# Attention-value stage with one paired row transfer per group, four buffers, one joint one-hot, and the count per source node moved into it

### What is the reference?

```python
h = (x @ W).reshape(n, H, C)
a_src = (h * att_src).sum(-1)
a_dst = (h * att_dst).sum(-1)
alpha = leaky(a_src[src] + a_dst[dst])
m = segment_max(alpha, dst)                     # per node and head
ex = exp(alpha - m[dst])
out = segment_sum(h[src] * ex / denom[dst], dst)
...
deg = segment_sum(ones, row)                    # edges per source node, layers 1 and 2
```

### What was edited?

In the attention-value stage the two row vectors of a group are stored interleaved in DRAM and come in one transfer of 320 KB, into one of four buffers, issued three groups ahead. VectorE compares both halves in one instruction of 1280 elements. The count per source node is made in this stage: the high one-hot is the one that the stage already has, the low one-hot is made by ScalarE as Relu(1 - (lo - lane)^2), five Squares and one Relu for a group, and TensorE does five more matmuls of 25 columns per group. In the layer 0 loop the two one-hots and the count matmul are gone. The layer 0 sums, the gathers and all that follows are unchanged.

```diff
@@ buffers
+ABUFS = 4
+        BCAST = carve(T12[:, 0:ABUFS * HALF * P].bitcast(BF16), 0, ABUFS, HALF * 2 * P)
+        LOC = ARENA[:, SPAD * 20:SPAD * 21]
+        LOD = carve(spread, 0, HALF, P)
+        LOA = carve(spread, HALF * P, 2, HALF, P)
+        OTB = carve(spread, 4 * HALF * P, 2, HALF * 2 * P)
+        OTP = carve(spread, 4 * HALF * P, 2, HALF, 2, P)
...
@@ sync: rows stored
-            for k, rows in enumerate((ROWB[:, 0], ROWB[:, 1], ROWH)):
-                sp.dma_start(rows_dram[k].rearrange("(g p l) -> p g l", p=P, l=P), rows).then_inc(ev("rows_stored"), 16)
+            pairs = pairs_dram.rearrange("(g p k l) -> p g k l", p=P, k=2, l=P)
+            for k in range(2):
+                sp.dma_start(pairs[:, :, k, :], ROWB[:, k]).then_inc(ev("rows_stored"), 16)
+            sp.dma_start(src_rows_dram.rearrange("(g p l) -> p g l", p=P, l=P), ROWH).then_inc(ev("rows_stored"), 16)
@@ tensor: attention values
-                    pe.wait_ge(ev("a_onehot"), n + 2)
+                    pe.wait_ge(ev("a_onehot"), n + ABUFS)
                     pe.wait_ge(ev("a_picked"), n)
                     pe.wait_ge(ev("a_adas_copied"), n)
...
                     last.then_inc(ev("a_values"), 1)
+                    pe.wait_ge(ev("a_low_onehot"), n)
+                    for k in range(HALF):
+                        last = pe.matmul(bank(7, NT), LOA[:, h, k, :], HIA[:, h, k, :], start=False, stop=False, skip_group_check=True)
+                    last.then_inc(ev("a_counts"), 1)
@@ tensor: layer 0
-                    last = pe.matmul(bank(7, NT), LOA0[:, h, k, :], HIA0[:, h, k, :], start=False, stop=False,
-                                     skip_group_check=True)
@@ scalar
-            def a_rows(i, h):
-
-                act.wait_ge(ev("a_onehot"), i * 2 + h + 1)
-                for k in range(2):
-                    act.dma_start(BCAST[:, h, k, :], rows_dram[k][bass.ds((i * RING + h * HALF) * P, HALF * P)].partition_broadcast(P)
-                                  ).then_inc(ev(f"a_rows_landed{h}"), 16)
...
+            def a_rows(i, b):
+
+                act.wait_ge(ev("a_onehot"), i * ABUFS + b + 1)
+                act.dma_start(BCAST[:, b],
+                              pairs_dram[bass.ds((i * ABUFS + b) * HALF * 2 * P, HALF * 2 * P)].partition_broadcast(P)
+                              ).then_inc(ev(f"a_rows_landed{b}"), 16)
+
+            def a_low(i, b):
+
+                n = i * ABUFS + b
+                act.wait_ge(ev("a_counts"), n + 1)
+                for k in range(HALF):
+                    last = act.activation(LOD[:, k, :], iota[:, :], ACT.Square, bias=LOC[:, bass.ds(n * HALF + k, 1)], scale=-1.0)
+                last.then_inc(ev("a_low_squares"), 1)
+                act.wait_ge(ev("a_low_squares"), n + 1)
+                act.activation(LOA[:, b % 2, :, :], LOD, ACT.Relu, bias=ones[:, 0:1], scale=-1.0).then_inc(ev("a_low_onehot"), 1)
+                act.wait_ge(ev("a_low_onehot"), n + 1)
...
+            for b in range(ABUFS - 1):
+                a_rows(0, b)
+            with act.Fori(0, GROUPS // ABUFS) as i:
+                for b in range(ABUFS):
+                    ahead = b + ABUFS - 1
+                    a_rows(i + ahead // ABUFS, ahead % ABUFS)
+                    a_low(i, b)
+                    a_adas(i, b)
@@ vector
-                v.wait_ge(ev(f"a_rows_landed{h}"), i * 32 + 32)
-                v.wait_ge(ev("a_picked"), n)
-                ts1(OTDST[:, h, :, :].rearrange("p k e -> p (k e)"), BCAST[:, h, 0, :], pcol[:, 0:1], ALU.is_equal)
-                ts1(OTLO[:, h, :, :].rearrange("p k e -> p (k e)"), BCAST[:, h, 1, :], pcol[:, 0:1], ALU.is_equal)
...
+                v.wait_ge(ev(f"a_rows_landed{b}"), i * 16 + 16)
+                v.wait_ge(ev("a_picked"), i * ABUFS + b + 1)
+                v.wait_ge(ev("a_counts"), i * ABUFS + b + 1)
+                ts1(OTB[:, h, :], BCAST[:, b, :], pcol[:, 0:1], ALU.is_equal)
                 tt(HIA[:, h, :, :], iotab[:, 0:NT].unsqueeze(1).broadcast_to([P, HALF, NT]),
...
@@ vector: after the stage
+            v.wait_ge(ev("a_counted"), 1)
+            link(v.tensor_copy(DIS[:, 1, :], bank(7, NT)))
@@ vector: layer 0
-                tt(LOA0[:, h, :, :], iotab[:, :].unsqueeze(1).broadcast_to(column),
-                   LOC[:, bass.ds(at, GROUP)].unsqueeze(2).broadcast_to(column), ALU.is_equal)
-                tt(HIA0[:, h, :, :], iotab[:, 0:NT].unsqueeze(1).broadcast_to([P, GROUP, NT]),
-                   HIC[:, bass.ds(at, GROUP)].unsqueeze(2).broadcast_to([P, GROUP, NT]), ALU.is_equal)
```

More of the change, by code:

```diff
@@ L40 @@
 LRING = LONG * GROUP
-assert GROUPS * GROUP == SLOTS
+assert GROUPS * GROUP == SLOTS and GROUPS % ABUFS == 2
 RING3 = 3 * RING
@@ L89, in gnn_stack @@
         h_dram = nc.dram_tensor("h_dram", (NPAD, D), F32, kind="Internal").ap()
-        rows_dram = [nc.dram_tensor(f"rows_dram{k}", (SPAD * P,), F16 if k == 2 else BF16, kind="Internal").ap() for k in range(3)]
+        pairs_dram = nc.dram_tensor("pairs_dram", (SPAD * 2 * P,), BF16, kind="Internal").ap()
+        src_rows_dram = nc.dram_tensor("src_rows_dram", (SPAD * P,), F16, kind="Internal").ap()
         g_dram = nc.dram_tensor("g_dram", (P, SLOTS, D), F32, kind="Internal").ap()
@@ L128, in gnn_stack @@
         spread = ACCB[:, 0:6 * HALF * P].bitcast(BF16)
-        BCAST = carve(spread, 0, 2, 2, HALF * P)
-        OTLO = carve(spread, 4 * HALF * P, 2, HALF, P)
-        OTDST = carve(spread, 6 * HALF * P, 2, HALF, P)
+        BCAST = carve(T12[:, 0:ABUFS * HALF * P].bitcast(BF16), 0, ABUFS, HALF * 2 * P)
[4 more added lines that the diff above has]
+        OTP = carve(spread, 4 * HALF * P, 2, HALF, 2, P)
         HIA = carve(spread, 8 * HALF * P, 2, HALF, NT)
         PICK = carve(ACCB, 6 * HALF * P, HALF, NT, HEADS)
-        LOA0 = carve(T12[:, 0:HALF * P].bitcast(BF16), 0, 2, HALF, P)
-        HIA0 = carve(T12[:, HALF * P:HALF * P + HALF * NT + 3].bitcast(BF16), 0, 2, HALF, NT)
         VT, AT = carve(T12, 0, SG, HEADS, P), carve(T12, SPAD * 4, SG, HEADS, P)
@@ L181, in gnn_stack @@
         HIC = sb("HIC", [P, SPAD], BF16)
-        LOC = sb("LOC", [P, SPAD], BF16)
         SRC = sb("SRC", [P, SPAD])
@@ L385, in _ @@
                     sp.wait_ge(ev("l1_repeats"), i * RING + (h + 1) * HALF)
-                    sp.dma_start(SRCROWS[:, h, :], rows_dram[2][bass.ds((i * RING + h * HALF) * P, HALF * P)].partition_broadcast(P)
+                    sp.dma_start(SRCROWS[:, h, :], src_rows_dram[bass.ds((i * RING + h * HALF) * P, HALF * P)].partition_broadcast(P)
                                  ).then_inc(ev(f"l1_rows_landed{h}"), 16)
@@ L535, in _ @@
             pe.wait_ge(ev("slots_loaded"), 32)
+            pe.matmul(bank(7, NT), identb[:, :], zerob[:, 0:1].broadcast_to([P, NT]), start=True, stop=False, skip_group_check=True
+                      ).then_inc(ev("l0_cleared"), 1)
+            pe.wait_ge(ev("l0_cleared"), 1)
             with pe.Fori(0, ITER) as i:
@@ L544, in _ @@
                         for part in range(3):
-                            pe.matmul(bank(h)[:, k * NT * HEADS:(k + 1) * NT * HEADS], OTLO[:, h, k, :],
+                            pe.matmul(bank(h)[:, k * NT * HEADS:(k + 1) * NT * HEADS], OTP[:, h, k, 1, :],
                                       ADNB[:, part, :, HEADS:2 * HEADS], start=(part == 0), stop=(part == 2))
                         for part in range(3):
-                            last = pe.matmul(bank(2 + h)[:, k * 8:(k + 1) * 8], OTDST[:, h, k, :],
+                            last = pe.matmul(bank(2 + h)[:, k * 8:(k + 1) * 8], OTP[:, h, k, 0, :],
                                              ADNB[:, part, bass.ds(ts[h * HALF + k], 1), :].rearrange("p a b -> p (a b)"),
@@ L551, in _ @@
                     last.then_inc(ev("a_values"), 1)
+                    pe.wait_ge(ev("a_low_onehot"), n)
+                    for k in range(HALF):
+                        last = pe.matmul(bank(7, NT), LOA[:, h, k, :], HIA[:, h, k, :], start=False, stop=False, skip_group_check=True)
+                    last.then_inc(ev("a_counts"), 1)
+            pe.wait_ge(ev("a_counts"), GROUPS + 2)
+            pe.sem_inc(ev("a_counted"), 1)
             pe.wait_ge(stage_done, STAGE["edge_values"])
@@ L594, in _ @@
             clear_nodes().then_inc(ev("l0_cleared"), 1)
-            pe.matmul(bank(7, NT), identb[:, :], zerob[:, 0:1].broadcast_to([P, NT]), start=True, stop=False, skip_group_check=True
-                      ).then_inc(ev("l0_cleared"), 1)
             pe.wait_ge(ev("l0_cleared"), 2)
@@ L610, in l0_sum @@
                               start=False, stop=False, skip_group_check=True)
-                    pe.matmul(EXTP[:, t, :].rearrange("p a b -> p (a b)"), onehot,
-                              EXF[:, bass.ds(i * LRING + q, 1), :].rearrange("p a b -> p (a b)"),
-                              start=False, stop=False, skip_group_check=True)
-                    last = pe.matmul(bank(7, NT), LOA0[:, h, k, :], HIA0[:, h, k, :], start=False, stop=False,
```

(50 more changed lines are left out.)

### What did one profiled run look like?

How to read it: one execution, slowest core, us unless ns; L and a number is a source line. 1 busy time by engine, 2 the same in 40 slices (tenths; PEclk the granted TensorE clock), 3 DMA queues, 4 the chain that set the end, 5 groups by cost and what they waited for, 6 DMA issues and landing times.

```text
span 5917.4 us, 125513 instructions
## 1 busy us (share of the span) xinstructions
PE 4354.5 (74%) x26532; PEld 3555.7 (60%) x26536; DVE 3648.0 (62%) x11013; ACT 1736.8 (29%) x5601; POOL 3859.8 (65%) x3352
## 2 busy tenths in 40 slices
PE   3444445999963989999767777777775488888884
PEld 2444444999963988888745555555554355555553
DVE  5555567555575544444565555555554688888886
ACT  0000000000000111111156666666664154444443
POOL 4666778750002777777648888888887277777771
PEclk6555555555555555555588888888888699999997
DMA  5777653542213333223224444444444354445541
GB/s 115 166 167 164 170 149 110 164 137 75 75 31 95 81 77 77 77 77 78 59 19 35 36 36 36 36 36 36 36 36 66 96 135 133 133 134 135 135 132 43
DMA packets 419837, 536.38 MB, mean 91 GB/s; under 512 B 89074, under 2 KB 319036, under 8 KB 419761
## 3 DMA queue, kind: packets, MB, share of 16 engines
q0 software_dynamic: 213152, 301.19, 26.7%
q10 hardware_dynamic: 71712, 108.82, 8.1%
q1 hardware_dynamic: 134897, 125.62, 6.9%
HBM read 408.31 MB, written 127.00 MB: 90 GB/s over the span
## 4 chain that ended last, share of the span: by engine, by line
PE 24%; DMA 23%; POOL 19%; issue 15%; DVE 13%; ACT 2%; ACTq 1%; SPq 1%; DVEq 1%; POOLq 0%
POOL ACCB L456 12%; DMA acc_dram<-GR,ARENA 12%; PE WIDE L609 9%; DMA ACCB<-rows_dram 6%; POOL acc_dram L465 5%; DMA ARENA<-p_dram,SRCI 4%; PE WIDE L611 3%; POOL ARENA L482 2%; DVE ARENA L998 2%; PE WIDE L545 2%; PE WIDE L720 2%; DVE T L998 2%; PE WIDE L702 1%; DVE ARENA L1518 1%; PE WIDE L647 1%
## 5 line engine op out<-in xcount | busy, mean ns | idle before, releaser
L465 POOL DMA_INDIRECT acc_dram<-GR,ARENA x830 | 1283.3, 1546 | 351.8 <-ACT GR L808 221.7
L448 POOL DMA_INDIRECT GR<-h_dram,SRCI x830 | 880.5, 1061 | 355.2 <-issue 236.7
L482 POOL DMA_INDIRECT ARENA<-p_dram,SRCI x830 | 865.8, 1043 | 302.8 <-issue 155.7
L456 POOL DMA_INDIRECT ACCB<-h_dram,SRCI x830 | 804.1, 969 | 276.8 <-issue 251.7
L720 PEld LDWEIGHTS WIDE<-ACCB 128*128 128x128 f32 x3320 | 544.8, 221 | 391.5 <-issue 282.9
L720 PE MATMUL WIDE<-ACCB 128*128 128x128 f32 x3320 | 597.7, 310 | 234.9 <-issue 234.9
L647 PE MATMUL WIDE<-ACCB 128*128 128x128 f32 x1660 | 649.6, 495 | 118.6 <-DMA ACCB<-h_dram,SRCI 70.8
L998 DVE TENSOR_TENSOR ACCB<-iota,DLC 128x640 f32<-128x640 f32 x332 | 274.7, 827 | 689.8 <-PE WIDE L649 372.6
L1427 DVE SCALAR_TENSOR_TENSOR ACCB<-WIDE,ARENA,ACCB 128x128 f32<-128x128 f32 x1660 | 568.2, 351 | 181.1 <-ACT ACCB L906 162.3
L609 PE MATMUL WIDE<-ACCB 128*128 128x128 f32 x1660 | 642.6, 491 | 32.1 <-DVE ACCB L998 32.1
L545 PE MATMUL WIDE<-ACCB 128*128 128x100 bf16 x2490 | 335.6, 270 | 407.3 <-DVE ACCB L998 352.9
(11 more groups left out here) (317 smaller groups left out, 8217.3 us busy)
## 6 DMA issues: line engine op xcount, KB each, us to landing
ACCB<-rows_dram ACTq DMA_DIRECT2D x332, 160.0 KB
g_dram<-GR SPq DMA_DIRECT2D x166, 320.0 KB
ACCB<-g_dram ACTq DMA_DIRECT2D x166, 320.0 KB, 3.0
ARENA<-rows_dram SPq DMA_DIRECT2D x166, 160.0 KB, 3.0
GR<-h_dram,SRCI POOLq DMA_INDIRECT x830
ACCB<-h_dram,SRCI POOLq DMA_INDIRECT x830, 2.6
acc_dram<-GR,ARENA POOLq DMA_INDIRECT x830
GR<-in_attr SPq DMA_DIRECT2D x830, 16.0 KB
```

The costliest lines, as they stand in the source:

```text
L448: pool.indirect_dma_start(GR[:, q, :], None, h_dram[:, :], row_of(j)).then_inc(landed[q], 16)
L456: pool.indirect_dma_start(GX[:, q, :], None, h_dram[:, :], row_of(j)).then_inc(l1_landed[q], 16)
L465: pool.indirect_dma_start(acc_dram[q % NACC][:, :], bass.IndirectOffsetOnAxis(ap=SCI[:, j:j + 1], axis=0), GR[:, q, :], None, compute_op=A ...
L482: pool.indirect_dma_start(HC3[:, j % RING3, :], None, p_dram[:, :], bass.IndirectOffsetOnAxis(ap=SRCI[:, j:j + 1], axis=0)).then_inc(lande ...
```

### How long did it take before?

| what | value |
|---|---|
| median of 3 runs | 5915.19 us |
| profiled execution: its time / its span | 5919.16 us / 5917.4 us |
| granted TensorE clock, mean of the span | 0.706 |
| attention-value stage | 94 to 853 us |
| maxima and exponentials | 853 to 967 us |
| layer 0 loop | 967 to 1700 us |
| last gather of layer 0 issued by GpSimd | 1282 us |
| busy PE / DVE / ACT / POOL of the span | 74% / 62% / 29% / 65% |

### Did it help?

Faster: a run takes 1.3% less time than it did.

The changed kernel takes 5841.04 us, the median of 4 runs (5840.11 to 5842.65), against 5915.66 us for the kernel before beside it: ratio 0.9869, 95% interval 0.9857 to 0.9881. It is faster by 75 us, where 360 us were forecast, and the time lies outside the stated range. The gain of 1.3% is clear of noise but under 2%; by a threshold of 2% the outcome is "same", to which the prediction gave 0.01.

What follows compares the result with a forecast made beforehand. The prediction took the row transfer to bound the attention stage and TensorE layer 0. Savings of 210 and 183 us, together 393, were cut by the gathers to 360, giving 5555 us, 8 times in 10 between 5490 and 5650.

Steps and rivals of the forecast that it cites:

- The row transfer held the stage, and fetching three groups ahead ends that.: Attention stage: the row transfer sets the pace, VectorE idle 251.8 us; with rows three groups ahead this wait vanishes.
- After that the busiest engine sets the pace, 3.3 us per group, 210 us saved.: Attention stage: without the transfer wait the busiest engine sets 3.3 us per group, 548 us instead of 759, 210 us saved.
- ScalarE needs about 3.3 us per group with its new work.: Attention stage: Squares, Relu and copy take 2.5 us, with transfer issue and two waits beside; 3.3 us per group estimated.
- The count's removal gives 0.22 us per slot of layer 0, 183 us.: Layer 0: the count's weight load starts 0.22 us before the next slot's first; its removal saves 830 x 0.22 = 183 us.
- The gathers would cut the sum, layer 0 ending at 1340 us.: Layer 0: its last groups run up to GpSimd's gathers, so it ends at 1340 us, not 1307; 360 us saved, not 393.
- The strongest way to slower, ScalarE's chain serial with TensorE at 5.9 us per group.: Attention stage: ScalarE's chain serial with TensorE, 5.9 us per group, stage 220 us longer, time about 5955 us; slower given 0.03.

### Why was the prediction wrong in size?

The change made the kernel faster, as forecast, but by 75 us and not by 360. Two savings were put far too high. The attention stage gave back 52 us where 210 were forecast, and layer 0, from which the count per source node was taken, gave 22 where 183 were forecast. The main cause in the attention stage: it did not run at the pace of its busiest engine, because TensorE's queue, which is taken in order, had become the longest chain, with a reload of registers and a wait for ScalarE in it. With neither of the two in the stage a group took 2.57 us and not 4.22.

**The row transfer held the stage, and fetching three groups ahead ends that.** Right. VectorE waited 251.8 us for rows in 623 us of the stage before. After the change it was idle 5.1 us in 600 ahead of the comparison, and in no run with rows fetched ahead does its list of waits name a row transfer.

**After that the busiest engine sets the pace, 3.3 us per group, 210 us saved.** This step failed: the stage took 4.22 us per group and saved 52 us. TensorE was costed by its busy time, 2.2 us and 0.5 for the counts; its idle time was put at nothing. But its loop also reloads ten tile numbers into registers for each pair of groups, which leaves TensorE idle by turns 1.7 us and 2.9 to 3.8 us. Before the change this mostly ran beside the wait for rows: of TensorE's idle time between 200 and 800 us, 269.5 us ended on instructions of VectorE that make the one-hots and masks, and 32.5 us on nothing that the profile shows ("issue"). Yet a sign of it was in that trace:

```profile
605.66 0.28 DVE L998 TENSOR_TENSOR ACCB<-iotab,HIC 128x125 bf16<-128x125 bf16 x1
...
607.30 0.41 PE L545 MATMUL WIDE<-ACCB 128*128 128x100 bf16 x3 [3.08 <-issue]
```

The one-hots of a pair's first group were ready at 605.94 us, and TensorE began 1.36 us later. The moved counts then put a wait for ScalarE's Relu (the last step of its low one-hot), 1.15 us per pair, into the same queue just ahead of the reload. Four kernels with the rows fetched ahead separate the two:

| attention stage, us per group | tile numbers in registers, reloaded | tile numbers fixed |
|---|---|---|
| counts in the stage | 4.22 | 3.41 |
| counts out of it | 3.52 | 2.57 |

Counts cost 0.70 us with the registers there, the registers 0.81 us with the counts there (136 us of the whole time), and both together 1.65 of the 4.22 us. Fixing the tile numbers takes away the reload and also some 0.4 us per group by which products addressed by a register run slower; how the 0.81 us divide between the two was not tested. Only with both out does the busiest engine, VectorE with 2.4 us busy per group, set the pace. That the wait and the reload add up in series was shown by moving the second group's counts behind the next reload, all else and the result equal: the kernel took 5770.2 instead of 5841.0 us.

**ScalarE needs about 3.3 us per group with its new work.** The size was right: with fixed tile numbers its copies came 3.30 us apart and the stage ran at 3.41. In the changed kernel ScalarE was not full, busy 432 of 705 us.

**The count's removal gives 0.22 us per slot of layer 0, 183 us.** This term was put eight times too high: it gave 0.027 us, 22 us. The 0.22 us was the distance between the start of the count's weight load and the start of the next slot's. But the distance between two starts is not the cost of the first: with the count the three loads of a slot started 0.39, 0.28 and 0.22 us after one another, without it the two that were left 0.43 and 0.43. With only the count taken out of the kernel before, the slots went from 0.880 to 0.854 us. With 9 columns instead of 128 in the message matmul they stayed at 0.854, so by elimination the two float32 weight loads of a slot, 0.427 us each, set it. The Trainium skill ("TensorE: Matmul & The Clock Gate", section on weight-path perf modes) says that a fast weight load is on for 128 weights of a type other than FP32; by that, the count's bf16 load is the cheap one of the three. The trace fits: 0.027 us added by it against 0.427 for each float32 load, at the granted clock of 0.50. That this mode is the reason no run shows; part of the bf16 load may also have been hidden beside the matmuls.

**The gathers would cut the sum, layer 0 ending at 1340 us.** Never reached: layer 0 ended at 1627 us and the last gather was issued at 1248 us. The 33 us taken off for it were not lost, which by chance made the total a little less wrong: 158 and 161 us too much in the two savings, less these 33, give the 286 us by which the forecast was off. That a faster attention stage delays the gathers by tens of us was borne out where the stage was fastest (2.57 us per group): the last came 41 us later than before, and layer 0, whose last slot began 54 us after it, was still TensorE's.

**The strongest way to slower, ScalarE's chain serial with TensorE at 5.9 us per group.** The mechanism was there for half of the groups, and not in that size: TensorE's products of a pair's first group, ScalarE's copy of them, its Squares and its Relu, and the counts of the second group ran one after the other, which cost TensorE one wait of 1.15 us per pair.

Not settled: what in the reload takes the time (loads, register moves, or both), and why the hole at a pair's start is by turns 1.7 and 2.9 to 3.8 us. The Trainium skill ("DMA: Bandwidth & Descriptors", section on latency and other measured facts) gives a floor of about 600 ns for a tensor_load; no run here resolves a single one.

### What carries over to other kernels?

Before the wait that sets a loop's pace is taken away, walk each engine's queue in order, and count what now hides behind that wait: register loads, waits for other engines, loop ends. Busy time doesn't hold them. On TensorE read what an instruction costs from the step of a loop with and without it, and not from the distance between two starts: a small bf16 matmul beside float32 ones can be almost free, and moving it to another stage can cost more than it returns (here the rows alone, with the count left in layer 0, gave 168 us, rows and count together 75).

### What did the runs show of the hardware?

- At the granted clock of 0.50, the lower of its two levels (1.2 GHz), a float32 matmul with 128x128 weights (two weight loads of its own) took 0.427 us of TensorE's time whether 9 or 128 columns followed; a bf16 load with 25 columns added 0.027 us to a slot of two such matmuls.
- A load of ten values into TensorE's registers at the start of a loop pass left TensorE idle by turns 1.7 us and 2.94 to 3.79 us in the changed kernel (200 to 400 us); with the values fixed at most 0.4 us was left.
- Products addressed by a tile number in a register ran slower than the same products at a fixed address: the six matmuls of a slot started 0.41 us after those of the slot before, against 0.33 us (means from 300 to 360 us).
- Five Squares of 128x128 on ScalarE, back to back, took 1.57 us, 0.31 each, and the Relu of 128x640 0.83 us.
